# A fused five-layer tower: values product with the values stationary and its own table of sums, results in the residual's ring, routing tables on ScalarE

**Trace summary.** The page is one execution under the profiler, slowest core; times in us unless marked ns, Lnnn a source line. Parts: engine busy times, 40 slices in busy tenths (PEclk is TensorE's granted clock), DMA queues, the critical chain, the costliest instruction groups (busy, mean ns, idle before and its releaser), DMA issues. The chain is left out here.

```text
span 1457.9 us, 25562 instructions
## 1 busy us (share of the span) xinstructions
PE 1276.7 (88%) x8732; PEld 826.3 (57%) x8748; DVE 808.6 (55%) x1839; ACT 672.8 (46%) x1275; POOL 526.2 (36%) x578
## 2 busy tenths in 40 slices
PE   4988989989948998599999999999998619999994
PEld 4878978979724443244455555555455415666662
DVE  2576567775749996324457566676457382222221
ACT  2665556655627776133253444345434203444441
POOL 2131121401117775122335353445245122444342
PEclk9899799897969999699999999999999759999997
DMA  8236235241132221233223333535116534564643
GB/s 182 72 96 152 74 91 135 80 115 58 56 113 73 87 80 65 64 114 102 65 87 121 106 114 123 169 126 164 44 44 273 211 109 113 139 136 98 146 77 40
DMA packets 98430, 157.26 MB, mean 108 GB/s; under 512 B 26784, under 2 KB 56992, under 8 KB 97696
## 3 DMA queue, kind: packets, MB, share of 16 engines
q1 hardware_dynamic: 89776, 122.43, 27.9%
q0 software_dynamic: 8128, 18.88, 7.0%
q10 hardware_dynamic: 432, 14.68, 2.4%
...
HBM read 111.91 MB, written 44.04 MB: 107 GB/s over the span
## 5 line engine op out<-in xcount | busy, mean ns | idle before, releaser
L355 PE MATMUL t_pp<-t_px,t_tr 128*128 128x128 f32 (+7 forms) x1408 | 209.5, 298 | 5.1 <-ACT t_tr L232 2.0
L355 PEld LDWEIGHTS t_pp<-t_px,t_tr 128*128 128x128 f32 x1408 | 191.2, 211 | 27.1 <-issue 18.8
L230 ACT COPY t_tr<-t_tt 64x512 f32<-64x512 f32 x176 | 101.8, 578 | 116.2 <-PE t_tt L322 112.5
L2030 PE MATMUL e_up<-f_arena,e_xTt 128*128 (+1 forms) x576 | 136.7, 316 | 4.4 <-ACT e_xTt L2091 4.4
L1577 PE MATMUL f_gate<-w_arena,f_arena 128*128 128x512 f16 x528 | 123.2, 384 | 1.4 <-DVE w_arena L1176 1.4
L1577 PE MATMUL f_up<-w_arena,f_arena 128*128 128x512 f16 x528 | 121.2, 379 | 0.9 <-DVE f_o L1190 0.9
L2127 DVE SCALAR_TENSOR_TENSOR e_hid<-e_up,e_sl 128x352 f32<-128x352 f32 x36 | 18.9, 525 | 174.2 <-PE e_up L2030 155.0
L322 PE MATMUL t_tt<-t_ident,t_px 128*64 128x128 f32 x704 | 113.8, 287 | 0.0
L2001 POOL DMA_INDIRECT out_dram<-e_y,e_token x36 | 56.4, 1566 | 128.2 <-ACT e_y L2101 59.9
L1362 POOL TENSOR_TENSOR w_arena<-f_hid,w_arena 128x512 f16<-128x512 f32 x44 | 52.0, 1181 | 130.5 <-ACT w_arena L1453 130.5
L2030 PE MATMUL e_up<-w_arena,e_xTt 128*128 (+1 forms) x288 | 90.9, 316 | 0.0
(11 more groups left out here) (322 smaller groups left out, 2726.2 us busy)
## 6 DMA issues: line engine op xcount, KB each, us to landing
...
```

Source lines behind the costliest of these rows:

```text
L230: nc.scalar.copy(tr[0:64, hs, :], tt[s][0:64, :, :])
L355: last = nc.tensor.matmul(o, left, right, start=True, stop=True)
L2030: last = nc.tensor.matmul(up[p][own, half, 0:F], xT[p][:, xpart * KD + k, own], w1[wp][:, bass.ds(w + at, F)], start=(n == 0), stop=(n == ...
```

**Old kernel.**

- time, median of 3 runs: 1461.21 us (1460.35 to 1462.24)
- profiled execution: 1459.76 us, its span 1457.9 us
- busy, PE (matmul): 1276.7 us, 88%
- busy, VectorE: 808.6 us, 55%
- busy, ScalarE: 672.8 us, 46%
- busy, GpSimd: 526.2 us, 36%

**Task.**

```python
scores = einsum('bhqd,bhkd->bhqk', q, k) / sqrt(64) + mask        # causal, window
probs = softmax(tanh(scores / 30) * 30)
out = einsum('bhqk,bhkd->bhqd', probs, v)
h = h + einsum('bso,ho->bsh', out_by_token, Wo)
...
logits = layernorm(h) @ wg.T
topk_w, topk_i = top_k(softmax(logits), 2); topk_w /= sum(topk_w) + EPS
for e in experts: h += C[:, e] * (silu(a) * b) @ w2[e]     # C: topk_w scattered to experts
```

**Patch.**

- The values product has the values (64 x 64) stationary and the exponentials (256 columns) moving, so its result comes out with the head dimension on partitions; a second product with a matrix of ones writes the sums of the exponentials, repeated over 64 partitions. The column of ones in `vx` and the four transposes of the result (`o_turn`) are gone. The reciprocal is taken of all 128 x 512 sums, in place of 128 x 8.
- The attention result is written over the tile's residual in `oring` (six buffers) and stored from there; the token rows `xs` have four buffers.
- In the routing, ScalarE makes the first third of `spread_to` in 40 calls, in place of one call of GpSimd; `at_pos` is made in 5 calls of f16 in place of 40; two memsets are moved behind it; three casts are gone.
- The step numbers of the tail are rewritten.

```diff
-    ao = two("s_o", [128, D])
+    ao = lambda t: oring[:, t % RING, :]
-    xs = two("r_xs", [128, 2 * D], F16)
+    XS = 4
+    xs = [sb(f"r_xs{s}", [128, 2 * D], F16) for s in range(XS)]
...
         def finish(t):
-            wait(dve, a_ready, t - RING + 1)
+            wait(dve, r_xn, t - RING + 1)
+            wait(dve, stored[t % RING], 16 * (t // RING))
...
         def divide(t):
             dve.wait_ge(pv_done, t + 1)
-            got = bank_bc[:, :, 0:4 * (HD + 1)].rearrange("p s (c d) -> p s c d", d=HD + 1)
-            V.reciprocal(rs[:, :, :], got[:, :, :, HD]).then_inc(inverted, 1)
+            wait(dve, ohi, t)
+            wait(dve, olo, t)
+            V.reciprocal(of[:, :, :], bank_bc[:, :, 4 * HD:8 * HD]).then_inc(inverted, 1)
             dve.wait_ge(inverted, t + 1)
-            wait(dve, ot_done, t)
-            V.tensor_tensor(of[:, :, :, :], got[:, :, :, 0:HD], rs[:, :, :].rearrange("p s (c o) -> p s c o", o=1).to_broadcast([128, 2, 4, HD]),
-                            ALU.mult).then_inc(of_ready, 1)
+            V.tensor_tensor(of[:, :, :], bank_bc[:, :, 0:4 * HD], of[:, :, :], ALU.mult).then_inc(of_ready, 1)
...
         def a_finish(t):
             dve.wait_ge(wo_done, t + 1)
-            wait(dve, stored[t % 2], 16 * (t // 2))
-            V.scalar_tensor_tensor(ao[t % 2][:, :], bank_d[:, :], 1.0 / UNIT, oring[:, t % RING, :], ALU.mult, ALU.add).then_inc(a_ready, 1)
+            V.scalar_tensor_tensor(ao(t), bank_d[:, :], 1.0 / UNIT, oring[:, t % RING, :], ALU.mult, ALU.add).then_inc(a_ready, 1)
...
         def row_high(t):
             act.wait_ge(r_xn, t + 1)
-            wait(act, kept[t % 2], 16 * (t // 2))
-            wait(act, r_turned, t - 1)
+            wait(act, kept[t % XS], 16 * (t // XS))
+            wait(act, r_turned, t - XS + 1)
...
         def values(t):
-            for q in range(2):
-                for hp in range(2):
-                    for kv in range(2):
-                        at = (hp * 2 + kv) * (HD + 1)
-                        last = nc.tensor.matmul(bank_bc[:, q, at:at + HD + 1], ms[64 * q:64 * q + 64, kv, 2 * hp:2 * hp + 2, :].rearrange("p h q -> p (h q)"),
-                                                vx[t % 2][64 * q:64 * q + 64, kv, :], start=True, stop=True)
+            for left, lo in ((vx[t % 2][:, :, :], 0), (None, 4 * HD)):
+                for kv in range(2):
+                    for q in range(2):
+                        at = slice(64 * q, 64 * q + 64)
+                        last = nc.tensor.matmul(bank_bc[64 * kv:64 * kv + 64, q, lo:lo + 4 * HD], ones[at, :] if left is None else left[at, kv, :],
+                                                ms[at, kv, :, :].rearrange("p h q -> p (h q)"), start=True, stop=True)
...
-        def o_turn(t):
-            for q in range(2):
-                for hp in range(2):
-                    at = (q * 2 + hp) * 128
-                    last = nc.tensor.transpose(bank_d[:, at:at + 128], of[:, q, 2 * hp:2 * hp + 2, :].rearrange("p v d -> p (v d)"), ident[:, :])
...
         def route_scalar(act):
+            act.wait_ge(tiled, 1)
+            for j in range(PLACED):
+                n = j % TILES if j < 2 * TILES else 0
+                last = nc.scalar.activation(spread_to[:, j, 0, :], at_tile[:, j, :], ACT.Copy, scale=ids[:, n:n + 1])
+            last.then_inc(ids_ready, 1)
-        def route_gpsimd(pool):
-            nc.gpsimd.tensor_tensor(spread_to[:, :, 0, :], at_tile[:, :, :], spread(values[:, 0, :], N), ALU.mult).then_inc(pool_ready, 1)
...
-            nc.vector.memset(hT[0][F - 256:128, :, :], 0.0)
-            nc.vector.memset(hT[1][F - 256:128, :, :], 0.0).then_inc(cleared, 1)
...
-            for j in range(PLACED):
-                last = V.tensor_scalar(at_pos[:, j, :], lanes, pos_f[:, j:j + 1], None, ALU.is_equal)
-                if j % 8 == 7:
-                    last.then_inc(at_ready, 1)
+            for q in range(PLACED // 8):
+                part = slice(8 * q, 8 * q + 8)
+                V.tensor_tensor(at_pos[:, part, :], over(lanes, 8), spread(pos_h[:, part], 128), ALU.is_equal).then_inc(at_ready, 1)
+            nc.vector.memset(hT[0][F - 256:128, :, :], 0.0)
+            nc.vector.memset(hT[1][F - 256:128, :, :], 0.0).then_inc(cleared, 1)
```

`o_high` and `o_low` read `of` in place of the turned copy in `bank_d`, the output product waits for `olo` and `a_ready` itself, and of `TAIL` one pair of lines shows the manner:

```diff
-        "a_divide": {116: 7, 163: 8, 172: 9, 183: 10, 205: 11, 233: 12, 246: 13, 252: 14, 260: 15},
+        "a_divide": {113: 7, 165: 8, 179: 9, 187: 10, 192: 11, 238: 12, 244: 13, 249: 14, 255: 15},
```

More of the change, by code:

```diff
@@ L899, in fp4_and_attention @@
     BEGIN = [SEG * b + 27 + off for b in range(NB) for off in ((0, 8, 17, 25) if b < NB - 1 else (0, 4, 8, 12))]
-    FIRST, TAIL_FROM, LAST = -19, SEG * (NB - 1), 271
+    FIRST, TAIL_FROM, LAST = -19, SEG * (NB - 1), 270
     TAIL = {
[L902 to L923, removed]
-        "a_divide": {116: 7, 163: 8, 172: 9, 183: 10, 205: 11, 233: 12, 246: 13, 252: 14, 260: 15},
[L925 to L955, removed]
@@ new lines, in fp4_and_attention @@
+        "a_stats": {106: 9, 110: 10, 121: 11, 196: 12, 203: 13, 211: 14, 220: 15},
+        "a_root": {107: 9, 111: 10, 124: 11, 197: 12, 204: 13, 211: 14, 220: 15},
+        "a_norm": {109: 9, 114: 10, 129: 11, 198: 12, 205: 13, 213: 14, 222: 15},
+        "a_turn": {113: 9, 126: 10, 139: 11, 199: 12, 207: 13, 214: 14, 223: 15},
+        "a_x_high": {114: 9, 134: 10, 146: 11, 201: 12, 208: 13, 215: 14, 225: 15},
+        "a_x_low": {119: 9, 135: 10, 147: 11, 201: 12, 208: 13, 216: 14, 225: 15},
@@ new lines, in fp4_and_attention @@
+        "a_qkv": {130: 9, 144: 10, 153: 11, 205: 12, 209: 13, 218: 14, 226: 15},
+        "a_take_v": {135: 9, 147: 10, 156: 11, 206: 12, 213: 13, 221: 14, 230: 15},
+        "a_rotate": {136: 9, 148: 10, 157: 11, 206: 12, 214: 13, 223: 14, 231: 15},
+        "a_rope": {137: 9, 150: 10, 159: 11, 207: 12, 214: 13, 223: 14, 233: 15},
+        "a_means": {102: 8, 139: 9, 155: 10, 162: 11, 209: 12, 217: 13, 226: 14, 235: 15},
+        "a_centre": {105: 8, 140: 9, 156: 10, 170: 11, 210: 12, 219: 13, 227: 14, 237: 15},
@@ new lines, in fp4_and_attention @@
+        "a_square": {108: 8, 142: 9, 158: 10, 172: 11, 211: 12, 220: 13, 229: 14, 239: 15},
+        "a_vars": {112: 8, 145: 9, 160: 10, 174: 11, 212: 12, 221: 13, 230: 14, 240: 15},
+        "a_head_root": {113: 8, 146: 9, 161: 10, 176: 11, 213: 12, 222: 13, 231: 14, 241: 15},
+        "a_scale": {115: 8, 152: 9, 167: 10, 183: 11, 215: 12, 224: 13, 236: 14, 246: 15},
+        "a_qk_turn": {136: 8, 158: 9, 171: 10, 184: 11, 221: 12, 233: 13, 238: 14, 247: 15},
+        "a_qk_take": {137: 8, 160: 9, 173: 10, 186: 11, 222: 12, 235: 13, 240: 14, 248: 15},
@@ new lines, in fp4_and_attention @@
+        "a_scores": {149: 8, 161: 9, 175: 10, 187: 11, 230: 12, 236: 13, 240: 14, 250: 15},
+        "a_mask": {104: 7, 150: 8, 169: 9, 180: 10, 188: 11, 232: 12, 237: 13, 243: 14, 251: 15},
+        "a_exp": {105: 7, 151: 8, 170: 9, 181: 10, 189: 11, 233: 12, 238: 13, 244: 14, 252: 15},
+        "a_values": {110: 7, 164: 8, 177: 9, 183: 10, 190: 11, 234: 12, 241: 13, 246: 14, 253: 15},
+        "a_divide": {113: 7, 165: 8, 179: 9, 187: 10, 192: 11, 238: 12, 244: 13, 249: 14, 255: 15},
+        "a_o_high": {115: 7, 167: 8, 182: 9, 190: 10, 224: 11, 241: 12, 247: 13, 250: 14, 257: 15},
@@ new lines, in fp4_and_attention @@
+        "a_o_low": {117: 7, 171: 8, 186: 9, 191: 10, 228: 11, 241: 12, 247: 13, 252: 14, 259: 15},
+        "a_out": {119: 7, 179: 8, 189: 9, 222: 10, 231: 11, 242: 12, 249: 13, 255: 14, 260: 15},
+        "a_finish": {107: 6, 123: 7, 182: 8, 190: 9, 229: 10, 234: 11, 248: 12, 253: 13, 258: 14, 262: 15},
+        "a_store": {109: 6, 126: 7, 183: 8, 191: 9, 229: 10, 235: 11, 249: 12, 254: 13, 259: 14, 262: 15},
+        "r_root": {109: 6, 126: 7, 183: 8, 191: 9, 229: 10, 236: 11, 249: 12, 254: 13, 259: 14, 263: 15},
@@ new lines, in fp4_and_attention @@
+        "r_norm": {120: 6, 128: 7, 185: 8, 195: 9, 233: 10, 242: 11, 250: 12, 256: 13, 261: 14, 264: 15},
+        "r_high": {121: 6, 129: 7, 193: 8, 199: 9, 234: 10, 245: 11, 256: 12, 259: 13, 263: 14, 265: 15},
+        "r_low": {121: 6, 130: 7, 194: 8, 199: 9, 235: 10, 246: 11, 256: 12, 260: 13, 264: 14, 265: 15},
+        "r_store": {125: 6, 131: 7, 194: 8, 200: 9, 236: 10, 247: 11, 256: 12, 260: 13, 264: 14, 266: 15},
+        "r_turn": {106: 5, 192: 6, 197: 7, 217: 8, 244: 9, 254: 10, 258: 11, 261: 12, 264: 13, 266: 14, 268: 15},
@@ new lines, in fp4_and_attention @@
+        "r_take": {109: 5, 194: 6, 198: 7, 218: 8, 246: 9, 255: 10, 258: 11, 262: 12, 264: 13, 266: 14, 268: 15},
+        "r_logits": {115: 5, 194: 6, 202: 7, 224: 8, 252: 9, 256: 10, 259: 11, 263: 12, 265: 13, 267: 14, 269: 15},
+        "r_keep": {118: 5, 197: 6, 204: 7, 227: 8, 254: 9, 257: 10, 260: 11, 263: 12, 265: 13, 267: 14, 269: 15},
+        "up_gate": {102: 0, 111: 1, 116: 2, 128: 3, 137: 4, 146: 5, 156: 6, 163: 7, 166: 8, 172: 9, 178: 10},
+        "up_up": {107: 0, 114: 1, 122: 2, 133: 3, 140: 4, 150: 5, 159: 6, 165: 7, 168: 8, 176: 9, 181: 10},
```

(127 more changed lines are left out.)

2 lines of the change are left out of this document (removed).

**After the run.** About level: a run takes 0.34% less time than it did.

| | before | after |
|---|---|---|
| median of 20 runs each, us | 1462.87 (1457.66 to 1468.62) | 1457.39 (1453.49 to 1469.94) |
| ratio, 95% interval | | 0.9966 (0.995 to 0.9981) |
| profiled execution, us | 1459.76, span 1457.9 | 1456.26, span 1454.5 |
| busy PE, DVE, ACT, POOL, us | 1276.7, 808.6, 672.8, 526.2 | 1263.1, 848.8, 677.5, 526.6 |

The account below looks back on a forecast made before the run. TensorE was taken as the limit until about 1100 us, while attention and the FP4 network share it. Sum: 1461.2 - 12 (TensorE work) + 3 (held-up evictions) - 2 (tail) - 1 (routing) = 1449 us, range 1442 to 1461.

Parts of the forecast that it names:

- TensorE's work saved: Attention's values product and transposes, before the tail: 0.98 us less TensorE work per tile, some 12 us gained over about twelve tiles.
- Reciprocal of 512 elements: VectorE, each attention tile: the longer reciprocal should take some 3.3 us, 3.1 more per tile.
- I take back 3 us: TensorE-limited stretch: a few in-order VectorE reciprocals delay the FP4 product's eviction and so TensorE, costing 3 us.
- The tail, net 2 us: Tail: ring of six removes a 6.67 us store wait, transposes leave the chain, longer reciprocals join it; net 2 us gained.
- The routing, 1 us: Routing: VectorE's table products go faster, forty ScalarE calls set TensorE's start; with moved memsets, 1 us gained.
- The strongest way to the other side: Most tiles and tail: reciprocals add 50 us to VectorE, holding up TensorE; kernel ends near 1468 us; slower given 0.10.

**Why the prediction was wrong.**

The forecast was 1449 us from 1461.2, 12 us gained; the chip gave 1457.39 us against 1462.87, a ratio of 0.9966 (0.995 to 0.9981), some 5 us. The main cause of the small gain: VectorE's new reciprocal of 512 elements per partition (3.35 us, 16 times) stood, in two of the four blocks of 512 tokens, a few short instructions ahead of the eviction that lets TensorE start the block's down products. TensorE idled 5.24 and 5.18 us there, and ran the next eleven matmuls at the lower clock (4.85 and 4.72 us in place of 2.53). With the division of only those two tiles moved two steps later, behind the eviction, the kernel took 1445.77 us beside 1463.98 for the kernel before in the same rounds, a ratio of 0.9898 (0.9863 to 0.9933), and the stage of FP4 and attention 546.4 us in place of 555.7.

- **TensorE's work saved, 0.98 us per tile, 12 us ahead of the tail and counted almost in full: right in size, too high in worth.** 37.7 us of values product and transposes became 22.0, that is 15.7 us over 16 tiles, 0.98 each. But only 9.4 us of it were had even with the two divisions moved: the stage then takes 546.4 us, against 555.8 with the ring and the routing alone. In the first three blocks seven tiles' 6.9 us of saved work gave 3.4 us (354.2 to 350.8); 2.1 us of the rest are waits of the projection for the moved divisions. In the last block nine tiles' 8.8 us gave 6.0 us (201.6 to 195.6), together with the rewritten steps.
- **Reciprocal of 512 elements about 3.3 us: right** (3.35 measured, 53.6 us in all). The estimate came from the difference between 8 and 16 elements. The Trainium skill, "VectorE: DVE Perf Modes", section "First, the fixed hardware budget", describes the reciprocal as an iterated division; the trace agrees in so far as the multiplication of the same shape takes 0.69 us.
- **"A few of these blocks will hold up the FP4 product's eviction and so TensorE: I take back 3 us": the step that failed.** The mechanism was named and mis-sized. It took back 9.3 us of the stage, measured by moving two divisions, and made the first three blocks 360.5 us long where they took 353.7 before. With 9.3 in place of 3 the forecast's own sum gives 1455.5 us. What was left out was, first, that one eviction per block is unlike the others: it releases the down products, and TensorE has nothing to do until then; VectorE was already late for it in the kernel before (it ended 1.5 us after the product, with 1.14 us of idle time). Second, the idle gap costs again after its end, through the clock: in the two places together the eleven matmuls took 4.5 us longer, of the 10.4 us that the rows add up to.
- **The tail, net 2 us: the parts can't be told one by one, but the reciprocals hardly counted there.** The ring of six took the store wait of 6.67 us away, and with it, the four row buffers and the new routing alone, all else as before, the kernel took 1456.32 us, ratio 0.9936 (0.9911 to 0.9961), the stage 5.4 us shorter. So the ring was worth 5.4 us, more than the net 2 counted for the tail. Writing a constant in place of the reciprocal (0.69 us, attention result undivided) did not shorten the stretch from the last down product to the routing (69.2 us against 69.3), nor the whole last block (195.1 against 195.2). The charge made for the last tiles' reciprocals in the tail was not seen. How much the rewritten steps of the tail took or gave is open.
- **The routing, 1 us: near.** It was 1.65 us. VectorE's two table products fell from 5.63 to 3.23 us with GpSimd's gone, and the 40 ScalarE calls (8.70 us) set TensorE's start, as said. That start did not come earlier, 23.6 us into the routing against 23.1; the gain lies behind it, where TensorE no longer waits between five groups of matmuls.
- **The strongest way to the other side (1468 us, the reciprocals holding TensorE up in most tiles) did not come.** They held it up in two places out of sixteen tiles, and one wait of 0.4 us beside.

In sum: the ring gained 5.4 us and the routing 1.65; the new values product took 15.7 us of work from TensorE and, as placed, gave all of it back: with it the stage takes 555.7 us and without it 555.8. Of that, 9.3 us are the two stalls. Of the other 6 us, as far as the run with the moved divisions shows, 3.4 were lost in the first three blocks, 2.1 of them as waits for those divisions, and 2.8 in the last block, where the cause stays open. That the product was counted too high and the ring too low, by some 3 us each, nearly cancels, and is luck. The profiled execution also lost 3.5 us in the expert stage, behind TensorE's last matmul, to transfers that the change does not touch.
